# A fused adapter, feed-forward and quantised-layer kernel: the first adapter product takes picked weights of each batch's own adapter on four column tiles of TensorE

## The chip, the core and the metric

The kernel runs on one core of one Trainium2 chip. The metric is the device time of one execution in microseconds. The engines are named as in the profile: PE is TensorE's matmul, PEld its weight load (which overlaps PE), DVE is VectorE, ACT is ScalarE, POOL is GpSimd, SP is SyncE, which here only issues transfers.

## The reference

What matters here is the low-rank adapter and what it is added to. There are 32 batches of 128 tokens with 2048 features, eight adapters of rank 16, and one adapter index for each batch:

```
B_sel = B[adapter_ids]                          # (32, 16, 2048)
A_sel = A[adapter_ids]                          # (32, 2048, 16)
Bx  = einsum('bni,bri->bnr', x, B_sel)          # the product of this change
cond = einsum('bnr,bor->bno', Bx, A_sel)
```

The adapter's output goes through a permuted, 16-headed feed-forward layer (`gelu(t @ up) @ down`), is added to x, and the sum goes through a session-dependent two-layer mixer and a 6-bit dequantised 2048x2048 layer. All inputs are float32; the kernel keeps about float32 precision by splitting operands in a high and a low part, or, in the product of this change, by plain float32 matmuls.

## The kernel before

**Stages.** Stage 0 prepares tables and, for each pair of heads, the product of `up` with the adapters' A rows (`weights`, L719), split in three bfloat16 parts and stored to `g_dram`. Stage 1 is 128 steps: 4 quarters of the heads, and in each 8 groups of four batches, and in each 4 steps, one for each head. Stage 2 is the dequantised layer.

**The product of this change.** For a group g of four batches (512 tokens) the product Bx is made in four chunks c of four k tiles (128 features each). `load_chunk` (SP) brings a chunk of the transposed x in two halves `xch[h]`, each of which is loaded anew when PE has used it (`s_xcu`). `bx_chunk` (PE, L731) multiplies it by `bcol`, which holds the 16 ranks of all eight adapters side by side: 128 output rows, in PSUM bank `TY`. `bx_add` (DVE, L1237 for c = 0, L1241 else) adds the chunk to `bx_sb`, 128x512. After the fourth chunk `bx_select` (PE, L743) multiplies by `sel`, a 0/1 matrix that DVE makes for each batch (L1232), which keeps the ranks of the batch's adapter and copies them to eight places of 16 rows; ACT copies the result back to `bx_sb` (`bx_copy`, L951). It is then split in three bfloat16 parts `bxp` (DVE's `bx_parts` for groups 0 and 1, POOL's `later_bx` for groups 2 to 7: L600, L603, L606, L609) and stored to `bx_dram` (four transfers); SP loads it as `bxw` for the four steps of that group in each quarter.

**Where the chunks run.** Groups 0 and 1 are made in stage 0 (`stage0_order`, chunk by chunk between the `weights` products). Groups 2 to 7 are made in the first 24 steps of stage 1, a chunk in each step (`AHEAD` = 2 groups ahead). The other 104 steps have no chunk.

**A step on PE**, in program order: `hidden` part 0 (L769), the transposes of an earlier x1 (L858), the first half of the down product (L790), `hidden` part 1, the chunk if there is one, the second half of the down product, `turn_y` (L804), the select product in each fourth step, `load_adapters` in each fourth step (four register loads, TENSOR_LOAD, at k % 4 = 2), the mixer's two products (L823, L839). `turn_y` writes `TY`, the bank of the chunk, so with a chunk in the step it waits for `bx_add`:

```
if group is None:
    wait(pe, s_ye, v + CREDIT)
else:
    pe.wait_ge(s_bxa, HQ * group + k % HQ + 1)
```

**A step on DVE**, in program order: the mask of y (L1293), the mixer's high and low part (L1302, L1304), the low part of the first gelu (L1278), the low part of x1 (L1324), the low part of the second gelu (L1278), `bx_add`, and the sum of x and the down product (L1336). L1293 waits for ACT's `add_b2` (L1028), which waits for PE's L839. So there is a ring through the engines: L839, L1028, DVE's list up to `bx_add`, `turn_y`, L823, L839.

**A step on ACT**: the two gelus, each twice (L982, L984), the high part of x1 (L1040), the copy of the turned y (L1004), the mixer's gelu (L1013), `add_b2` (L1028).

**POOL** issues the gathers of x (`gather_x`, L554), of session weights (`gather_w`, L563) and the scatter of x1 (`scatter_x1`, L571), which waits for L1336 of its step. At its start it gathers the rows of A (L543, 16 transfers), which DVE needs after its tables (L1215). `later_bx` stands before the fourth scatter of a group.

Of the kernel before, what the change touches and what calls it, by code (L numbers as in the profile page):

```python
# [26 lines left out]
F32 = mybir.dt.float32  # L27
# [27 lines left out]
CREDIT = 1  # L55
NP = NG // 2
# [38 lines left out]
def stage0_order(chunk, select, weights):  # L95
# [3 lines left out]
    for n in range(AHEAD * HQ):  # L99
        chunk(n // HQ, n % HQ)  # L100
        for pair in pairs.get(n, ()):
            weights(pair)
        if n % HQ == HQ - 1:
            select(n // HQ)
# [8 lines left out]
def build(nc, xT, adown, bdown, up, down, w_sess, b_sess, w2, b2, qw, dense, perm, perm_row,  # L113
          adapter, session, chan_len, time_len, ident, expand, rows, out):
    with ExitStack() as top:
# [47 lines left out]
        s_up = [sem(f"up_loaded{n}") for n in range(2)]  # L163
        s_bld = sem("b_loaded")
        s_apg = sem("a_rows_loaded")
# [11 lines left out]
        s_bxe = sem("bx_copied")  # L177
        s_sel = sem("select_ready")
        s_bxs = sem("bx_selected")
# [54 lines left out]
        bcol = sb(stb, "bcol", [P, NK, P], F32)  # L234
        xch = sb(stb, "xch", [P, 2, KC // 2, GT], F32)
        bx_sb = sb(stb, "bx_sb", [P, GT], F32)
        bxp = sb(stb, "bxp", [P, 3, GT], BF16)
        sel = sb(stb, "sel", [P, GB, P], F32)
        expand_sb = sb(stb, "expand_sb", [P, P], F32)
        amask = sb(stb, "amask", [P, B], F32)  # L240
# [89 lines left out]
        SMALL = 16 * 13  # L330
# [50 lines left out]
        def store_first_bx(eng, g):  # L381

            for lo, part in ((0, 0), (32, 1), (64, 2), (96, 0)):
                eng.dma_start(bx_dram[g, lo:lo + 32, :], bxp[lo:lo + 32, part, :]).then_inc(s_bst, 16)
# [15 lines left out]
        def _(sp):  # L400
# [42 lines left out]
            for q in range(NQ):  # L443
# [12 lines left out]
                def iteration(j, par):  # L456
# [7 lines left out]
                    if not (isinstance(j, int) and it == NIT - 1):  # L464
                        last = isinstance(j, int) and j == NG // 2 - 1 and par == 1
                        load_bx((2 * j + par + 1) % NG, 1 - par, 2 * HQ * it, 0 if q or last else 64 * it)
                if q == 0:
                    load_chunk(AHEAD, 0)
                    sp.wait_ge(s_bst, 64)
# [3 lines left out]
                    sp.wait_ge(s_bst, 64 * AHEAD)  # L473
# [5 lines left out]
                if q + 1 < NQ:  # L479
                    if q == 0:  # L480
                        sp.wait_ge(s_bst1, 64 * (NG - AHEAD))
# [57 lines left out]
        def _(pool):  # L539
            pool.wait_ge(s_perm, 16)  # L540
# [6 lines left out]
            pool.wait_ge(s_tab, 1)  # L547

# [42 lines left out]
            def later_bx(g):  # L591

                if isinstance(g, int) and g == AHEAD:
                    pool.wait_ge(s_bst, 64 * AHEAD)
                else:
                    pool.wait_ge(s_bst1, 64 * (g - AHEAD))
                    pool.sem_inc(s_seen, 1)
                pool.wait_ge(s_bxe, g + 1)
# [13 lines left out]
                for lo, part in ((0, 0), (32, 1), (64, 2), (96, 0)):  # L612
# [901 lines left out]
```

## Time and profile before

| | |
|---|---|
| median of 3 runs | 2101.49 us (2100.42 to 2101.49) |
| profiled execution | 2100.84 us, its span 2099.1 us |
| PE busy | 1948.4 us, 93% of the span |
| DVE busy | 1469.6 us, 70% |
| ACT busy | 1354.7 us, 65% |
| POOL busy | 920.7 us, 44% |
| L731 PE, the chunk product | 256 records, 129.2 us busy |
| L743 PE, the select product | 64 records, 8.7 us busy |

A float32 matmul leaves two records, two passes, so four k tiles leave eight. Busy time counts overlapping records as they stand in the trace; what a group of instructions is worth is read from start to start. The span divides in stage 0 (to about 127 us), the 24 steps with a chunk (to about 386 us), the 104 without (to about 1185 us) and stage 2.

### The profile page before, as it was taken

The page shows a single profiled execution, that of the slowest core. Times are in us where ns is not written, and L with a number is a line of the kernel's source. Part 1 is how long each engine was busy: PE and PEld are TensorE (multiplying, and loading weights), DVE is VectorE, ACT ScalarE, POOL GpSimd, SP SyncE. Part 2 cuts the span into 40 slices and gives each one's busy share as a digit, 9 for nine tenths or more (in the row PEclk, how much of TensorE's full clock was granted, in tenths as well). Part 3 has the DMA queues.
Part 4 walks back from the last instruction along what each step waited for, and adds up shares of the span by engine and source line. Part 5 has one row for each costly group of instructions (what it writes and reads, how often), then busy time and mean ns, then how long its engine had stood idle before and what let it go on. Part 6 is the DMA issues. An engine that isn't in the chain of part 4 may idle for free. (4 is left out here: it accounts for less than half of the span.)

```text
span 2099.1 us, 36396 instructions
## 1 busy us (share of the span) xinstructions
PE 1948.4 (93%) x10080; PEld 1512.6 (72%) x10081; DVE 1469.6 (70%) x1968; ACT 1354.7 (65%) x1843; POOL 920.7 (44%) x860
## 2 busy tenths in 40 slices
PE   4679999999999999999999699789999999999996
PEld 1236666778888788878888587667887788778875
DVE  3545656788888888888888678888366636763677
ACT  0135556788888888888888545545665566556554
POOL 4015444465555655565555176424132413241235
PEclk7789999999999999999999999999999999999998
DMA  6965555574456545474444388557457745764575
GB/s 234 307 202 196 170 202 181 164 195 148 152 175 183 156 153 165 147 203 152 155 141 161 121 299 267 169 185 227 159 176 233 234 156 174 239 225 155 184 232 190
DMA packets 226564, 397.11 MB, mean 189 GB/s; under 512 B 24465, under 2 KB 101905, under 8 KB 223890
## 3 DMA queue, kind: packets, MB, share of 16 engines
q1 hardware_dynamic: 101488, 198.38, 30.8%
q0 software_dynamic: 46848, 152.87, 21.7%
q10 hardware_dynamic: 78114, 44.55, 7.1%
q8 instruction: 46, 0.75, 0.1%
q14 instruction: 68, 0.56, 0.1%
HBM read 285.58 MB, written 110.12 MB: 189 GB/s over the span
## 5 line engine op out<-in xcount | busy, mean ns | idle before, releaser
L912 PE MATMUL psum<-yh,qf 128*128 128x512 f32 x1792 | 710.9, 397 | 50.1 <-DVE yl L1392 25.3
L914 PE MATMUL psum<-yl,qf 128*128 128x512 f32 x1792 | 706.3, 394 | 0.0
L912 PEld LDWEIGHTS psum<-yh,qf 128*128 128x128 f32 x1792 | 341.9, 191 | 135.5 <-issue 24.9
L1084 ACT ACTIVATE qf<-qi 128x1024 fp32r<-128x1024 int8 x224 | 238.2, 1063 | 282.7 <-PE psum L914 169.9
L678 POOL TENSOR_TENSOR x1r<-x1r,zero_part 128x512 f32<-128x512 f32 x128 | 197.3, 1541 | 484.8 <-ACT zero_part L1124 390.4
L914 PEld LDWEIGHTS psum<-yl,qf 128*128 128x128 f32 x1792 | 342.0, 191 | 70.2
L790 PE MATMUL psum<-act_h,dwt 128*128 128x512 f32 x1024 | 350.7, 423 | 2.7 <-DVE act_l L1278 2.6
L1278 DVE TENSOR_TENSOR act_l<-act_raw,act_h 128x1024 fp32r<-128x1024 f32 x256 | 317.8, 1241 | 31.0 <-ACT act_raw L984 31.0
L982 ACT ACTIVATE act_h<-psum 128x1024 fp32r<-128x1024 f32 x256 | 264.8, 1034 | 21.6 <-PE psum L769 21.5
L571 POOL DMA_INDIRECT x_rows<-xt,step_x_idx x128 | 144.2, 1126 | 284.1 <-DVE xt L1336 265.8
L984 ACT ACTIVATE act_raw<-psum 128x1024 f32<-128x1024 f32 x256 | 267.3, 1044 | 0.0
L1293 DVE SCALAR_TENSOR_TENSOR y_masked<-permrow_f,time_f,y_biased 128x512 f32<-128x512 f32 (+1 forms) x128 | 99.1, 774 | 202.1 <-ACT y_biased L1028 202.1
L1013 ACT ACTIVATE act_raw<-psum,bias_v 128x512 f32<-128x512 f32 x256 | 161.9, 684 | 113.8 <-PE psum L823 109.9
L790 PEld LDWEIGHTS psum<-act_h,dwt 128*128 128x128 f32 x1024 | 175.1, 189 | 37.6 <-issue 11.2
L790 PE MATMUL psum<-act_l,dwt 128*128 128x512 f32 x512 | 201.7, 394 | 0.0
L1392 DVE TENSOR_TENSOR yl<-y_sum,yh 128x512 fp32r<-128x512 f32 x160 | 129.5, 810 | 81.5 <-ACT yh L1101 81.5
L554 POOL DMA_INDIRECT xt<-xT,step_x_idx x128 | 157.7, 1232 | 58.4 <-issue 31.7
L563 POOL DMA_INDIRECT ws<-ws_parts,step_w_idx x128 | 156.8, 1225 | 59.4 <-issue 35.5
L823 PE MATMUL psum<-x1c_h,ws 128*128 128x512 f32 x512 | 169.6, 412 | 7.6 <-issue 7.6
L769 PEld LDWEIGHTS psum<-bxw,gw 112*128 x2048 | 116.5, 98 | 82.2 <-issue 81.5
L1433 DVE SCALAR_TENSOR_TENSOR out_rows<-dense_t,dense_sb,x1r 128x512 f32<-128x512 f32 x128 | 111.7, 876 | 90.8 <-POOL x1r L678 70.0
L769 PE MATMUL psum<-bxw,gw 112*128 112x128 bf16 x2048 | 160.6, 221 | 12.4 <-DMA bxw<-bx_parts 12.3
(107 smaller groups left out, 3010.8 us busy)
## 6 DMA issues: line engine op xcount, KB each, us to landing
y_raw_a<-y_rows SPq DMA_DIRECT2D x288, 256.0 KB, 4.3
xch<-xT SPq DMA_DIRECT2D x64, 512.0 KB, 4.4
x1r<-x_rows SPq DMA_DIRECT2D x128, 256.0 KB, 4.5
out<-out_rows POOLq DMA_DIRECT2D x128, 256.0 KB, 4.1
y_rows<-y_turned ACTq DMA_DIRECT2D x120, 256.0 KB
y_raw_b<-y_rows SPq DMA_DIRECT2D x96, 256.0 KB, 4.5
gw<-g_parts SPq DMA_DIRECT2D x48, 256.0 KB, 4.6
g_parts<-gpart ACTq DMA_DIRECT2D x24, 256.0 KB, 6.4
```

The source lines that it names most:

```text
L554: nc.gpsimd.indirect_dma_start(xt[:, par, hq, :], None, xT[:], bass.IndirectOffsetOnAxis(ap=sx_idx[:, par, hq:hq + 1], axis=0)).then_inc(s ...
L678: nc.gpsimd.tensor_tensor(x1r[:, n % 4, :], x1r[:, n % 4, :], zt[:, n % 2, :], ALU.add).then_inc(s_xz, 1)
L769: mm = nc.tensor.matmul(u[:, m, b * C:(b + 1) * C], g_tile, bxw[0:KG, k // HQ, b * C:(b + 1) * C], start=True, stop=True)
L790: mm = nc.tensor.matmul(DN, dwt[:, hq, w, m, :], a[:, dn[1] % 2, m // 2, m % 2, :], start=(m == 0 and n == 0), stop=(m == MT - 1 and n == 2))
L823: mm = nc.tensor.matmul(u[:, x, :], ws[:, par, b, w, x * P:(x + 1) * P], a[:, par, b, :], start=(n == 0), stop=(n == 2))
L912: nc.tensor.matmul(psum[:, n, :], qf[:, x % QF, n * P:(n + 1) * P], yh[:, x % 4, :], start=first_mm, stop=False, skip_group_check=True)
L914: mm = nc.tensor.matmul(psum[:, n, :], qf[:, x % QF, n * P:(n + 1) * P], yl[:, x % 4, :], start=False, stop=kk == HK - 1, skip_group_check ...
L982: nc.scalar.activation(ah[:, k % 2, part, :, :], U[(k + part) % 2], ACT.Gelu)
L984: nc.scalar.activation(raw[:, part, :, :], U[(k + part) % 2], ACT.Gelu).then_inc(s_gl, 1)
L1013: a = nc.scalar.activation(raw[:, 2, x, :], U[k % 2][:, x, :], ACT.Gelu, bias=bias_v[:, x, bass.ds(b, 1)])
L1084: nc.scalar.activation(qf[:, x % QF, :], qi[:, p, kk, :], ACT.Copy).then_inc(s_qf, 1)
L1278: v.tensor_tensor(al[:, par, slot, :, :], raw[:, slot, :, :], ah[:, par, slot, :, :].bitcast(F32), ALU.subtract).then_inc(done_sem, 1)
```

## The change

The 16 ranks of each batch's own adapter are picked beforehand, by POOL, out of `bcol` into `b_selected`: four copies of 128x256 for a group (`pick_b`), each from an address that a register holds, so four register loads ahead of them. `bx_chunk` then has one matmul for each k tile and batch: stationary 128x32 (the 16 picked columns of the k tile and the 16 of the next, of which only the first 16 output rows are used), moving 128x128, output on the PSUM partitions 32b to 32b+31 of the first 128 columns of `TY`. That is column tile b of four. `bx_add` and the three-part split work on 128x128 in place of 128x512. The select product, DVE's `sel`, ACT's copy and one input are gone. The store makes the copies that `sel` made: 12 transfers for a group in place of 4, in pieces of 256 bytes in place of 1024.

```
-        bx_sb = sb(stb, "bx_sb", [P, GT], F32)
-        bxp = sb(stb, "bxp", [P, 3, GT], BF16)
+        bx_sb = sb(stb, "bx_sb", [P, C], F32)
+        bxp = sb(stb, "bxp", [P, 3, C], BF16)
...
+            def pick_b(g, ids):
+
+                par = g % 2
+                if g >= 2:
+                    pool.wait_ge(s_xcu, 2 * HQ * (g - 1))
+                for b in range(GB):
+                    pool.reg_load(b_regs[b], ids[:, g * GB + b:g * GB + b + 1])
+                for b in range(GB):
+                    a = pool.snap(b_regs[b], min_val=0, max_val=NA - 1)
+                    nc.gpsimd.tensor_copy(
+                        bsel[:, par, b, 0:NK * R].rearrange("p (k r o) -> p k r o", r=R, o=1),
+                        bcol[:].rearrange("p k (r a) -> p k r a", a=NA)[:, :, :, bass.ds(a, 1)]).then_inc(s_bpk[par], 1)
+
+            nc.gpsimd.memset(bsel[:, :, :, NK * R:], 0.0).then_inc(s_bpk[0], 1)
+            pool.wait_ge(s_bpk[0], 1)
+            pool.wait_ge(s_bid, 32)
+            pool.wait_ge(s_bld, 16)
+            pick_b(0, ad_i[0:1, :])
             pool.wait_ge(s_perm, 16)
...
             pool.wait_ge(s_apg, 16 * NK)
             pool.wait_ge(s_tab, 1)
+            ids = ad_v[0:1, :, :].rearrange("p i b -> p (i b)")
+            pick_b(1, ids)
+            pick_b(2, ids)
...
                 for hq in range(HQ):
+                    if hq == 1 and group is not None and group + 1 < NG:
+                        pick_b(group + 1, ids)
                     if hq == HQ - 1 and group is not None:
                         later_bx(group)
...
-                    mm = nc.tensor.matmul(TY, bcol[:, c * KC + k, :], xch[:, h, k % (KC // 2), :],
-                                          start=(k == 0), stop=(k == KC - 1))
+                    for b in range(GB):
+                        mm = nc.tensor.matmul(TY[32 * b:32 * b + 32, 0:C],
+                                              bsel[:, par, b, (c * KC + k) * R:(c * KC + k + 2) * R],
+                                              xch[:, h, k % (KC // 2), b * C:(b + 1) * C],
+                                              start=(k == 0), stop=(k == KC - 1))
...
-            def bx_select(g):
-
-                pe.wait_ge(s_bxa, HQ * (g + 1))
-                pe.wait_ge(s_sel, g + 1)
-                if isinstance(g, int) and g < AHEAD:
-                    wait(pe, s_bxe, g)
-                for b in range(GB):
-                    mm = nc.tensor.matmul(YP[:, b * C:(b + 1) * C], sel[:, b, :],
-                                          bx_sb[:, b * C:(b + 1) * C], start=True, stop=True)
-                mm.then_inc(s_bxs, 1)
...
-                for lo, part in ((0, 0), (32, 1), (64, 2), (96, 0)):
-                    pool.dma_start(bx_dram[bass.ds(g, 1), lo:lo + 32, :].rearrange("o p t -> (o p) t"),
-                                   bxp[lo:lo + 32, part, :]).then_inc(s_bst1, 16)
+                for b in range(GB):
+                    cols, rows_b = slice(b * C, (b + 1) * C), slice(32 * b, 32 * b + R)
+                    for copy in range(2):
+                        pool.dma_start(bx_dram[g, 0:96, cols].rearrange("(x c r) t -> c r x t", x=3, c=2)[copy],
+                                      bxp[rows_b, :, :]).then_inc(s_bst1, 16)
+                    pool.dma_start(bx_dram[g, 96:128, cols].rearrange("(c r) t -> r c t", c=2),
+                                  bxp[rows_b, 0, :].rearrange("p (o t) -> p o t", o=1).broadcast_to([R, 2, C])).then_inc(s_bst1, 16)
```

The same change shows in the order of PE's instructions at the end of a step of a group's fourth chunk. Before, from the chunk product (L731) through the second half of the down product (L790) and `turn_y` (L804) to the mixer:

```order
L731 MATMUL psum<-xch,bcol 128x512 x4
L790 MATMUL psum<-act_h,dwt 128x512 x2
L790 MATMUL psum<-act_l,dwt 128x512
L790 MATMUL psum<-act_h,dwt 128x512 x2
L790 MATMUL psum<-act_l,dwt 128x512
L804 MATMUL psum<-ident_sb,y_masked 128x128 x4
L738 ISA
L743 MATMUL psum<-bx_sb,sel 128x128 x4
L815 REGISTER_ALU
L823 MATMUL psum<-x1c_h,ws 128x512 x2
```

Now the same place reads, where L768 is the chunk product, L820 the down product, L834 `turn_y` and L853 the mixer:

```order
L768 MATMUL psum<-xch,b_selected 32x128 x16
L820 MATMUL psum<-act_h,dwt 128x512 x2
L820 MATMUL psum<-act_l,dwt 128x512
L820 MATMUL psum<-act_h,dwt 128x512 x2
L820 MATMUL psum<-act_l,dwt 128x512
L834 MATMUL psum<-ident_sb,y_masked 128x128 x4
L845 REGISTER_ALU
L853 MATMUL psum<-x1c_h,ws 128x512 x2
```

Four matmuls of 512 columns have become sixteen of 128, at the same place, and nothing stands any more between `turn_y` and the mixer.

On POOL the first stretch of stage 1 and the end of stage 0 are shown, where L571 is the scatter of x1 (`x_rows`) and L554 the gather of x. Before, from the gather of the A rows to the first split of a group:

```order
L543 DMA arow<-adown,perm_sb 128x128 x16
L550 COPY step_x_idx<-x_idx 128x4
L554 DMA xt<-xT,step_x_idx 128x512 x4
L550 COPY step_x_idx<-x_idx 128x4
L554 DMA xt<-xT,step_x_idx 128x512 x4
L559 COPY step_w_idx<-w_idx 128x4
L563 DMA ws<-ws_parts,step_w_idx 128x512 x4
L571 DMA x_rows<-xt,step_x_idx 16384x512 x3
L600 CAST bxp<-bx_sb 128x512
```

Now three groups are picked ahead of the first gather of x (the first of them ahead of the gather of A), where L566 is that gather of A and L551 the register loads; from the first pick to the second:

```order
L551 TENSOR_LOAD ad_i x4
L553 ISA
L554 COPY b_selected<-bcol 128x256
L553 ISA
L554 COPY b_selected<-bcol 128x256
L553 ISA
L554 COPY b_selected<-bcol 128x256
L553 ISA
L554 COPY b_selected<-bcol 128x256
L566 DMA arow<-adown,perm_sb 128x128 x16
L551 TENSOR_LOAD ad_v x4
```

The gather of A has moved behind four register loads and four copies, and the gathers of x (now L580) behind eight more of each.

## Rows read from the trace of the kernel before

**Rows 1.** Stages by window: busy of PE, PEld, DVE, ACT, POOL, clock, DMA share, GB/s

```profile
131.00:386.00 255.00, 241.71 (x1238) 161.46 (x1237) 151.93 (x207) 143.07 (x188) 109.80 (x116) 1.00 0.55 183
386.00:1185.00 799.00, 794.57 (x5098) 637.00 (x5097) 659.43 (x856) 699.51 (x960) 444.69 (x395) 1.00 0.54 162
```

**Rows 2.** Groups by line and form, 165 to 390 us: busy us, mean ns

```profile
L769 PE MATMUL psum<-bxw,gw 112*128 112x128 bf16 x320 | 24.9, 221 | 0.0
...
L743 PE MATMUL psum<-bx_sb,sel 128*128 128x128 f32 x40 | 5.4, 278 | 0.5 <-DVE bx_sb L1241 0.5
L743 PEld LDWEIGHTS psum<-bx_sb,sel 128*128 128x128 f32 x40 | 4.9, 192 | 0.9 <-DVE bx_sb L1241 0.9
```

**Rows 3.** Timeline of PE, a step with a chunk and one without: start, us

```profile
258.90 0.62 PE L769 MATMUL psum<-bxw,gw 112*128 112x128 bf16 x8
259.36 3.65 PE L731 MATMUL psum<-xch,bcol 128*128 128x512 f32 x8
...
264.25 0.60 PE L804 MATMUL psum<-ident_sb,y_masked 128*128 128x128 f32 x4
...
404.38 0.62 PE L769 MATMUL psum<-bxw,gw 112*128 112x128 bf16 x8
406.29 0.60 PE L804 MATMUL psum<-ident_sb,y_masked 128*128 128x128 f32 x4
```

**Rows 4.** Timeline of DVE in four steps with a chunk

```profile
246.83 1.65 DVE L1302 CAST mixer_h<-act_raw 128x1024 fp32r<-128x1024 f32 x1
252.53 0.69 DVE L1237 COPY bx_sb<-psum 128x512 f32<-128x512 f32 x1
258.29 0.69 DVE L1302 CAST mixer_h<-act_raw 128x1024 fp32r<-128x1024 f32 x1
263.05 0.69 DVE L1241 TENSOR_TENSOR bx_sb<-bx_sb,psum 128x512 f32<-128x512 f32 x1
273.89 0.69 DVE L1241 TENSOR_TENSOR bx_sb<-bx_sb,psum 128x512 f32<-128x512 f32 x1
286.88 0.87 DVE L1232 TENSOR_SCALAR sel<-expand_sb,amask 128x128 f32<-128x128 f32 x4
287.66 0.68 DVE L1241 TENSOR_TENSOR bx_sb<-bx_sb,psum 128x512 f32<-128x512 f32 x1
```

**Rows 5.** Timeline of PE behind the chunk in the same steps

```profile
253.36 0.63 PE L804 MATMUL psum<-ident_sb,y_masked 128*128 128x128 f32 x4 [0.42 <-DVE bx_sb L1237]
275.08 0.60 PE L804 MATMUL psum<-ident_sb,y_masked 128*128 128x128 f32 x4
277.59 0.72 PE L823 MATMUL psum<-x1c_h,ws 128*128 128x512 f32 x2 [1.91 <-issue]
288.49 0.63 PE L804 MATMUL psum<-ident_sb,y_masked 128*128 128x128 f32 x4 [0.23 <-DVE bx_sb L1241]
288.95 1.06 PE L743 MATMUL psum<-bx_sb,sel 128*128 128x128 f32 x8
289.77 0.70 PE L823 MATMUL psum<-x1c_h,ws 128*128 128x512 f32 x2
```

**Rows 6.** Timeline of DVE and PE in an early step, before the mixer runs

```profile
172.91 1.23 DVE L1278 TENSOR_TENSOR act_l<-act_raw,act_h 128x1024 fp32r<-128x1024 f32 x1 [1.41 <-ACT act_raw L984]
175.83 0.69 DVE L1336 TENSOR_TENSOR xt<-xt,psum 128x512 f32<-128x512 f32 x1 [0.64 <-PE psum L790]
176.57 0.66 PE L858 MATMUL psum<-ident_sb,xt 128*128 128x128 f32 x4 [0.32 <-DVE xt L1336]
```

**Rows 7.** Windows late in stage 0, columns as in rows 1

```profile
81.30:95.80 14.50, 8.94 (x16) 3.31 (x15) 6.84 (x9) 2.05 (x2) 0.00 (x0) 0.76 1.00 343
95.80:112.80 17.00, 8.48 (x12) 3.30 (x12) 6.77 (x11) 1.02 (x1) 0.00 (x0) 0.70 1.04 279
```

**Rows 8.** DMA issues of stage 0: KB each, median us to landing

```profile
bcol<-bdown SPq DMA_DIRECT2D x1, 0.5 KB, 6.5
```

**Rows 9.** Groups on POOL, 131 to 386 us: busy us, mean ns, idle before and what ended it

```profile
L571 POOL DMA_INDIRECT x_rows<-xt,step_x_idx x23 | 24.9, 1083 | 103.7 <-DVE xt L1336 101.4 <-issue 2.3
...
L613 POOL DMA_DIRECT2D bx_parts<-bxp x20 | 10.4, 528 | 4.2 <-POOL bxp L609 3.6
```

More of the change, by code:

```diff
@@ L55 @@
 CREDIT = 1
+BXS = 16 * 3 * GB
 NP = NG // 2
@@ L102, in stage0_order @@
             weights(pair)
-        if n % HQ == HQ - 1:
+        if select and n % HQ == HQ - 1:
             select(n // HQ)
@@ L163, in build @@
         s_up = [sem(f"up_loaded{n}") for n in range(2)]
+        s_bid = sem("adapter_ids_loaded")
         s_bld = sem("b_loaded")
+        s_bpk = [sem(f"b_picked{n}") for n in range(2)]
         s_apg = sem("a_rows_loaded")
@@ L539, in _ @@
         def _(pool):
+            b_regs = [pool.alloc_register(f"picked{b}") for b in range(GB)]
+            def pick_b(g, ids):
[14 more added lines that the diff above has]
+            pick_b(0, ad_i[0:1, :])
             pool.wait_ge(s_perm, 16)
@@ L654, in _ @@
                 pair(0)
-                with pool.Fori(1, NG // 2 - 1) as j:
-                    pair(j)
+                if q == 0:
+                    for j in range(1, NG // 2 - 1):
+                        pair(j)
+                else:
+                    with pool.Fori(1, NG // 2 - 1) as j:
+                        pair(j)
                 if q == NQ - 1:
@@ L709, in _ @@
         def _(pe):
-            pe.wait_ge(s_bld, 16)
             def weights(g):
@@ L833, in mixer_out @@
                         wait(pe, s_yb, v)
-                    if group is not None and k % HQ == HQ - 1:
-                        pe.wait_ge(s_bxe, group + 1)
                     n = 0
@@ L875, in step @@
                         turn_y()
-                    if group is not None and k % HQ == HQ - 1:
-                        bx_select(group)
                     if k % HQ == HQ // 2:
@@ L927, in _ @@
         def _(act):
-            for dst, src in ((ad_i, adapter), (rows_sb, rows), (expand_sb, expand), (se_i, session),
+            for dst, src in ((ad_i, adapter), (rows_sb, rows)):
+                act.dma_start(dst[:], src[:]).then_inc(s_bid, 16)
+            for dst, src in ((se_i, session),
                              (cl_i, chan_len), (tl_i, time_len), (ident_sb, ident), (b2_sb, b2)):
@@ L1046, in step @@
                         copy_turned()
-                    if group is not None and k % HQ == HQ - 1:
-                        bx_copy(group)
                     if m1:
@@ L1227, in bx_add @@
                 n = HQ * g + c
-                if c == HQ - 1:
-                    wait(dve, s_bxs, g)
-                    for b in range(GB):
-                        a = v.tensor_scalar(sel[:, b, :], expand_sb[:], amask[:, bass.ds(g * GB + b, 1)], None, ALU.mult)
-                    a.then_inc(s_sel, 1)
                 if c == 0:
```

56 lines of the change are left out of this document (27 added, 29 removed).

## The prediction

> **What bounds the kernel now.** I read the busy shares by stage first. In the 24 steps with a chunk PE is busy 241.7 of 255 us, at full clock (2.4 GHz), DVE 60% and ACT 56%; in the 104 steps without, PE is busy 794.6 of 799 us [rows 1]. So the chunk lies on PE, and PE is what the steps are short of. The change touches the 24 steps and stage 0; the 104 steps and stage 2 do the same work as before.
>
> Then the timeline of PE gives the chunk's price. From `hidden` part 1 to `turn_y` a step with a chunk takes 264.25 - 258.90 = 5.35 us, one without 406.29 - 404.38 = 1.91 us [rows 3]. The chunk costs 3.44 us, 0.43 us for each of its eight passes.
>
> Then I asked what ends `turn_y`'s wait, because it needs `bx_add`, and DVE is in a ring with PE. The timeline of DVE says that DVE is nearly as late as PE. In the step of rows 3 `bx_add` starts at 263.05, without any idle time before it [rows 4], while PE comes to `turn_y` at 264.25; with its 0.69 us and 0.15 us of handing over (287.66 + 0.68 to 288.49, where `turn_y` did wait for it [rows 4, 5]) DVE would allow 263.89. In the step of c = 0 and in that of c = 3, `turn_y` already waits for `bx_add`, 0.42 and 0.23 us [rows 5]. A faster chunk thus gains only what DVE's list allows.
>
> **The chunk product.** 32 passes of 128 columns take the place of eight of 512. What a pass of 128 columns costs is seen in the select product: eight in 1.06 us, the last one 0.28 long, so one starts each (1.06 - 0.28) / 7 = 0.111 us [rows 2, 5]. Three cases follow:
> - One tile after another: 32 x 0.111 = 3.55 us, no gain at all, as four quarter-sized matmuls stream as many columns as one whole.
> - Neighbouring tiles side by side. A matmul's two passes use the same tile, so the second waits for the first, but it can run beside the first pass of the next tile: 16 x 0.111 + 0.11 = 1.9 us.
> - All four side by side would be 8 x 0.111 = 0.9 us, but the pace of small matmuls holds it up: `hidden` starts eight in 0.62 us, the last 0.22 long, one each 0.057 us [rows 2, 3], and 32 x 0.057 = 1.8 us.
>
> The last two agree. To 1.9 I add the array running empty ahead of and behind the chunk, at most the 0.28 - 0.11 = 0.17 us by which a pass outlasts its turn, twice: 2.2 us for a chunk, a gain of 1.2 us on PE. The Trainium skill (TensorE: Matmul & The Clock Gate, Part 3) gives 2.38 times the rate for three column tiles; by that, as an estimate, the chunk would take 3.44 / 3, some 1.2 us, and for the reason below the step would be no shorter. The trace of before has no column tile, so none of this is shown here.
>
> **What a step gains, mixer running.** `bx_add` on 128 columns: DVE's four `sel` products of 128x128 take 0.87 us, less than 0.29 each, and the sum is as small [rows 4]. With it `turn_y` can start 0.29 + 0.15 = 0.44 us after `bx_add` starts:
> - c = 1: 263.05 + 0.44 = 263.49 against 264.25, a gain of 0.76. PE could give 1.24.
> - c = 0: 252.53 + 0.44 = 252.97 against 253.36, 0.39.
> - c = 2: 273.89 + 0.44 = 274.33 against 275.08. But behind `turn_y` stand four register loads that begin when its wait ends; L823 starts at 277.59, after 1.91 us idle "issue". That is 277.59 - (273.89 + 0.69 + 0.15) = 2.86 us behind the wait's end. In future 274.33 + 2.86 = 277.19, 0.40.
> - c = 3: `sel` is gone from DVE, so `bx_add` starts at 286.88, and `turn_y` at 287.32 against 288.49, 1.17. The select product between `turn_y` and the mixer, 288.95 to 289.77, is gone too: 0.82. Together 1.99 [rows 4, 5].
>
> Sum 3.54 us for four steps; 16 of the 24 steps are of this kind: 14.2 us. PE's chunk may be up to 2.4 us (3.44 less the largest gain on the ring, 1.0 after its present wait) before these numbers shrink.
>
> **The early steps**, before the mixer, have a shorter ring: the sum L1336, L858, the down product and `hidden`, ACT's gelu, DVE. DVE ends the low part at 172.91 + 1.23 = 174.14; then 0.29 and L1336's 0.69, and L858 at 175.2 against 176.57 [rows 6]. PE gives 1.24. So 1.2 us in each of six steps, less the second, for which I count nothing because the queues are still busy with stage 0's transfers, is 6; the two fourth steps add 0.9 and 2.0, the first step 1.2 of its own, together 10 us.
>
> **Stage 0.** Its last three chunk products stand in series with waits for `up`. Each takes 3.44 us at full clock, about 4.9 at the granted 0.70 [rows 7], and about half in future. That would be 6 to 7 us, but the DMA queues are busy 1.00 and 1.04 of these windows [rows 7] and hold every byte that still must come. POOL's moved steps: the first pick waits for `bcol`, the second load that SP issues, which lands 6.5 us after its issue [rows 8], then come four register loads and four copies, about 5 us; so PE starts some 3 us later, and the gather of A is through some 12 us later, still behind DVE's tables, which DVE needs first. The gathers of x, eight of 256 KB, move behind the third pick, which waits for group 0's last chunk; they leave a window in which PE waits for x and enter a fuller one. I take 5 us of gain, with 0 and 12 as bounds.
>
> **POOL and the stores.** For a group POOL gains eight transfers at 0.53 us and some pause [rows 9], 4.5 us, register loads as on PE, 2 to 3 us, and four copies of 256 strided elements. Between the nearest rows, a scatter issue of 1.08 us above and nothing below, I take 0.6 each. It loses three quarters of the split. That makes 6 to 9 us more in a period in which it waits 101.4 / 255 of the time for L1336 [rows 9], 17 us of four steps. It stays covered; above 17 us more it would be the bound. What POOL does cost is DVE's time: in the c = 0 step L1302 took 1.65 us in place of 0.69 while POOL's split ran [rows 4]. The shorter split gives that back, the picks may take it in another step: I let the two cancel.
>
> **Sum.** 14 + 10 + 5 = 29 us off the profiled 2100.84, which is 0.65 below the median: 2071 us, and as much for the median.
>
> **The rivals.**
> - *No overlap of tiles* (the array takes one tile's pass at a time). The chunk is 3.55 + 0.33 = 3.9 us. Steps of c = 0, 1, 2 lose up to 0.4, that of c = 3 gains 0.82 + 0.23 - 0.45; early steps lose 0.4 each. Sum about 0 to 3 us lost in stage 1, 0 to 4 gained in stage 0: 2095 to 2104, I say 2100. For it speaks that nothing in this trace runs two matmuls side by side.
> - *Weight loads that do not hide*, the one on the other side. In column tiling a load would have to wait until the running pass is out. A load of 128 columns takes 0.19 us in the select product [rows 2], where it hides, since a pass starts each 0.111 us; for 32 columns between a quarter of it and all. A pass then starts each 0.16 to 0.30 us, the chunk is 5.1 to 9.6 us, 24 steps lose 1.7 to 6.2 each less 6 for the select product: 2135 us or more. It decides from a chunk of 3.7 us on. The Trainium skill (the same page, Part 3, The mechanism) says that loads overlap running matmuls only when the row group differs, and column tiles share theirs. Against it the select product, whose loads share all rows with the running pass and hide.
> - *Half the gain*: POOL's copies hold L1302 or `bx_add` in two steps of each group, or stage 0 gives nothing, because the queues are full there: 2083 to 2094.
> - *More than that*: stage 0 gains 12 and a little from a ring that tightens: 2056 to 2060.
>
> **How the numbers follow.** Forecast, 2060 to 2083: 0.58. More gain: 0.05. Half the gain: 0.13. No overlap: 0.16. Loads that do not hide: 0.08. The range 2056 to 2100 takes all but the slow end and half of the no-overlap case. Within 0.2%, which is 4.2 us and about what a measurement tells from nothing: most of no overlap, 0.13; slower 0.09; faster 0.78.
>
> **What the changed profile would show.** From the first matmul of a chunk to the down product behind it, 1.8 to 2.4 us if tiles overlap in pairs, 3.5 or more if not. `turn_y` waiting for `bx_add` in every step of groups 2 to 7. The 24 steps with a chunk in some 231 us in place of 255. Stage 1 starting at 115 to 127 us. POOL's copies below 1.1 us. The prediction is wrong if the chunk is above 2.6 us, if DVE's list is held by POOL's copies, or if stage 0 ends later than before.

## The result, and the profile after

The changed kernel takes 2075.48 us (median of 4 runs, 2073.03 to 2076.89) against 2101.49 us (2100.42 to 2105.14): a ratio of 0.9863, 95% interval 0.9847 to 0.9880, 26 us less where the sum of the prediction had 29. The profiled executions took 2073.03 and 2100.84 us, with spans of 2071.3 and 2099.1. Two executions far slower than all others, 4791.61 us for mid_pick below and 2927.41 us for the kernel before beside it, are left out of the ratios and move the medians by about 0.5 us; nothing here explains them.

The first view is again that of the windows, now cut at the events that bound the stages: stage 0, the 24 steps with a chunk, the 104 without, stage 2. The columns are those of [rows 1]. Of the changed kernel:

```profile
0.00:114.80 114.80, 39.28 (x288) 17.39 (x289) 46.61 (x107) 11.39 (x10) 36.17 (x43) 0.80 0.89 290
114.80:352.40 237.60, 195.07 (x1775) 147.76 (x1776) 132.62 (x183) 142.98 (x184) 135.03 (x177) 0.94 0.59 200
352.40:1157.30 804.90, 799.38 (x5112) 640.57 (x5113) 659.70 (x858) 700.59 (x962) 449.93 (x404) 1.00 0.54 160
1157.30:2071.30 914.00, 840.98 (x3612) 682.52 (x3610) 606.89 (x789) 495.27 (x680) 343.47 (x317) 0.97 0.64 205
```

And of the kernel before, cut at the same events:

```profile
0.00:126.30 126.30, 64.84 (x113) 26.33 (x114) 52.91 (x116) 12.57 (x12) 24.35 (x30) 0.76 0.83 268
126.30:383.10 256.80, 243.51 (x1238) 161.80 (x1239) 151.60 (x207) 145.37 (x189) 110.52 (x117) 0.99 0.55 183
383.10:1185.60 802.50, 798.07 (x5119) 640.16 (x5120) 660.53 (x857) 701.31 (x963) 446.23 (x396) 1.00 0.53 161
```

Stage 0 is 11.5 us shorter, the 24 steps 19.2 us, the rest 2.9 us longer. Two things are to be seen in the second row of the changed kernel. PE is busy 195 of 237.6 us where it was busy 243.5 of 256.8: it has lost 48 us of work and the stage only 19 us of time. And the granted clock is 0.94 where it was 0.99.

The groups by form in that window (busy us, mean ns, idle before) give the product itself:

```profile
L768 PE MATMUL psum<-xch,b_selected 128*32 128x128 f32 x768 | 27.9, 288 | 6.2 <-POOL b_selected L554 5.5 <-DMA xch<-xT 0.8
L768 PEld LDWEIGHTS psum<-xch,b_selected 128*32 128x32 f32 x768 | 20.6, 114 | 9.2 <-issue 5.7 <-DMA xch<-xT 1.0
L834 PE MATMUL psum<-ident_sb,y_masked 128*128 128x128 f32 x61 | 9.7, 280 | 21.2 <-DVE bx_sb L1255 16.5 <-DVE bx_sb L1251 4.7
```

The last row is the new wait: `turn_y` (L834) stands 21.2 us for `bx_add`, which was 0.42 and 0.23 us a step, in two steps of four [rows 5]. The timeline of PE shows both in an ordinary step, `hidden` part 1 (L799), the chunk, `turn_y`, the transposes of x (L886), then the next step's:

```profile
225.75 0.62 PE L799 MATMUL psum<-bxw,gw 112*128 112x128 bf16 x8
226.30 1.08 PE L768 MATMUL psum<-xch,b_selected 128*32 128x128 f32 x32
...
230.31 0.63 PE L834 MATMUL psum<-ident_sb,y_masked 128*128 128x128 f32 x4 [1.33 <-DVE bx_sb L1251]
...
233.98 0.60 PE L886 MATMUL psum<-ident_sb,xt 128*128 128x128 f32 x4
...
240.39 0.63 PE L834 MATMUL psum<-ident_sb,y_masked 128*128 128x128 f32 x4 [1.32 <-DVE bx_sb L1255]
```

All 32 passes fit in 1.08 us; the chunk of [rows 3] took 3.65. Without its wait `turn_y` would start at 228.98, 3.23 us behind `hidden`; a step without a chunk has 1.91 there [rows 3], so a chunk costs PE 1.32 us in place of 3.44. DVE's timeline of the same step says why PE waits:

```profile
224.46 0.75 DVE L1307 SCALAR_TENSOR_TENSOR y_masked<-permrow_f,time_f,y_biased 128x512 f32<-128x512 f16 x1 [3.79 <-ACT y_biased L1051]
...
225.14 0.69 DVE L1316 CAST mixer_h<-act_raw 128x1024 fp32r<-128x1024 f32 x1
225.86 1.23 DVE L1318 TENSOR_TENSOR mixer_l<-act_raw,mixer_h 128x1024 fp32r<-128x1024 f32 x1
227.01 1.22 DVE L1292 TENSOR_TENSOR act_l<-act_raw,act_h 128x1024 fp32r<-128x1024 f32 x1
228.14 0.68 DVE L1338 TENSOR_TENSOR x1c_l<-psum,x1c_h 128x512 fp32r<-128x512 f32 x1
228.74 1.22 DVE L1292 TENSOR_TENSOR act_l<-act_raw,act_h 128x1024 fp32r<-128x1024 f32 x1
229.87 0.28 DVE L1251 COPY bx_sb<-psum 128x128 f32<-128x128 f32 x1
```

DVE waits 3.79 us for the biased y, which comes from the mixer behind the last `turn_y`, then works without a pause to `bx_add`. That is the ring of the prediction, 10.08 us long (230.31 to 240.39), and PE has 1.33 us of idle time in it.

Every fourth step does not keep to that. There the register loads stand between `turn_y` and the mixer; PE's timeline and the windows of this step and the one ahead of it:

```profile
250.47 0.63 PE L834 MATMUL psum<-ident_sb,y_masked 128*128 128x128 f32 x4 [1.33 <-DVE bx_sb L1255]
253.40 1.22 PE L853 MATMUL psum<-x1c_h,ws 128*128 128x512 f32 x2 [2.30 <-issue]
...
256.12 0.63 PE L867 MATMUL psum<-mixer_h,w2h 128*128 128x512 f32 x1
256.55 0.63 PE L867 MATMUL psum<-mixer_h,w2l 128*128 128x512 f32 x1
```

```profile
240.39:250.47 10.08, 8.75 (x81) 6.73 (x81) 6.25 (x10) 6.70 (x9) 7.30 (x8) 1.00 0.87 288
250.47:259.43 8.96, 6.66 (x25) 4.94 (x25) 0.45 (x1) 2.38 (x4) 3.85 (x6) 0.62 0.57 203
```

From `turn_y` to L886 this step takes 8.96 us where the ordinary one takes 3.67. 2.30 of that is the gap. Most of the rest is the clock: the granted share is 0.62, so most of this stretch ran at 1.2 GHz, and the products of L867 start 0.43 us apart. In the four such steps (8.96, 7.2, 7.9 and 5.5 us) the excess over 3.67 adds up to 14.9 us. Read from start to start, 8.9 of it is the later start of the mixer (2.93 us behind `turn_y` in this step, 0.38 in the ordinary one), and the other 6.0 the slower clock. The fourth of these steps has the same wait and a gap of 1.55 us, and its clock did not fall:

```profile
340.47:345.95 5.48, 3.93 (x25) 3.02 (x25) 0.45 (x1) 2.13 (x4) 2.46 (x3) 1.00 0.91 337
```

Before, the gap of [rows 5] was there as well, but not the wait ahead of it, and the window behind it reads 1.00:

```profile
275.08:280.50 5.42, 3.51 (x18) 2.59 (x17) 0.69 (x1) 1.73 (x3) 0.97 (x1) 1.00 0.74 271
```

Last, one chunk waits for its picked weights. PE's timeline and POOL's, at group 4:

```profile
180.65 1.94 PE L768 MATMUL psum<-xch,b_selected 128*32 128x128 f32 x32 [5.48 <-POOL b_selected L554]
```

```profile
174.62 1.23 POOL L597 DMA_INDIRECT x_rows<-xt,step_x_idx  x1 [0.30 <-issue]
175.85 4.65 POOL L554 COPY b_selected<-bcol 128x256 f32 x4
```

### The profile page after: what moved, and what is told of

Its sections match the earlier page's. It is cut to its first block and busy times, and to the rows that moved or that the text cites. A ratio compares the mean times of both kernels' runs of the same rounds, so it can differ in the third digit from the quotient of the medians.

```text
span 2071.3 us, 37802 instructions
## 1 busy us (share of the span) xinstructions
PE 1874.7 (91%) x10784; PEld 1488.2 (72%) x10785; DVE 1445.8 (70%) x1935; ACT 1350.2 (65%) x1835; POOL 964.6 (47%) x941
## 5 line engine op out<-in xcount | busy, mean ns | idle before, releaser
L820 PE MATMUL psum<-act_h,dwt 128*128 128x512 f32 x1024 | 346.3, 419 | 2.6 <-DVE act_l L1292 2.6
L820 PE MATMUL psum<-act_l,dwt 128*128 128x512 f32 x512 | 202.8, 396 | 0.0
L820 PEld LDWEIGHTS psum<-act_h,dwt 128*128 128x128 f32 x1024 | 174.7, 191 | 31.5 <-issue 4.9
L580 POOL DMA_INDIRECT xt<-xT,step_x_idx x128 | 160.7, 1255 | 58.3 <-issue 31.9
L799 PEld LDWEIGHTS psum<-bxw,gw 112*128 x2048 | 118.0, 99 | 91.2 <-issue 90.2
L799 PE MATMUL psum<-bxw,gw 112*128 112x128 bf16 x2048 | 162.6, 222 | 20.0 <-DMA bxw<-bx_parts 16.5
L853 PE MATMUL psum<-x1c_h,ws 128*128 128x512 f32 x512 | 171.4, 416 | 7.9 <-issue 7.9
```

The lines of the kernel that those rows point to most:

```text
L580: nc.gpsimd.indirect_dma_start(xt[:, par, hq, :], None, xT[:], bass.IndirectOffsetOnAxis(ap=sx_idx[:, par, hq:hq + 1], axis=0)).then_inc(s ...
L799: mm = nc.tensor.matmul(u[:, m, b * C:(b + 1) * C], g_tile, bxw[0:KG, k // HQ, b * C:(b + 1) * C], start=True, stop=True)
L820: mm = nc.tensor.matmul(DN, dwt[:, hq, w, m, :], a[:, dn[1] % 2, m // 2, m % 2, :], start=(m == 0 and n == 0), stop=(m == MT - 1 and n == 2))
L853: mm = nc.tensor.matmul(u[:, x, :], ws[:, par, b, w, x * P:(x + 1) * P], a[:, par, b, :], start=(n == 0), stop=(n == 2))
```

## The experiments

Each ratio is to the kernel before, run on the same chip.

**one_tile.** The same instructions, all on column tile 0. It leaves the separation of the batches out: their four products are summed in the same rows, and one more matmul at the start fills the bank.

```
-                        mm = nc.tensor.matmul(TY[32 * b:32 * b + 32, 0:C],
+                        mm = nc.tensor.matmul(TY[0:32, 0:C],
...
-                                              start=(k == 0), stop=(k == KC - 1))
+                                              start=(k == 0 and b == 0), stop=(k == KC - 1 and b == GB - 1))
```

> All sixteen matmuls of a chunk go to column tile 0 and are summed there over the four batches, so the product is not the reference's; the number of matmuls, their sizes, the waits and DVE's work stay (one extra matmul at the start fills the bank). Theory 'four tiles run side by side': now the 32 passes follow each other at 0.107 to 0.111 us, the chunk takes 3.5 us from first to last start in place of 0.8, PE again decides the steps, and the time is 2105 to 2115 us. Rival 'narrow matmuls are quick by themselves': the chunk stays at 1.1 us and the time at 2075.

2091.48 us, ratio 0.9945 (0.9928 to 0.9962). PE's timeline:

```profile
226.36 0.62 PE L802 MATMUL psum<-bxw,gw 112*128 112x128 bf16 x8
226.91 3.68 PE L771 MATMUL psum<-xch,b_selected 128*32 128x128 f32 x32
...
232.03 0.60 PE L837 MATMUL psum<-ident_sb,y_masked 128*128 128x128 f32 x4
```

On one tile a pass starts each (3.68 - 0.28) / 31 = 0.110 us, the select product's pace; on four each (1.08 - 0.28) / 31 = 0.026 us. In the single records of this chunk on four tiles the passes start in groups of four, about 7 ns apart, and the next group follows 0.109 us later, the pace of the one tile. So the tiles do run side by side, all four. The chunk costs 232.03 - 226.36 - 1.91 = 3.76 us, a little more than the old one. The forecast time was nevertheless missed, on the low side by 14 us: without any overlap the change still brings some 12 us. The windows place it: stage 0 is 119.1 us, the 24 steps are 250.7, so 7.2 and 6.1 us shorter than before. There the select product and the large copies out of PSUM are gone, the gathers of x are late in stage 0, and the clock of the 24 steps stays at 0.99; no run parts the first two. The overlap itself is worth the other 16 us (medians). This also corrects a rival of the prediction: without overlap it had 2100 us.

**tiles_in_turn.** In each half chunk all matmuls of batch 0, then all of batch 1, and so on:

```
-                for k in range(KC):
...
-                    for b in range(GB):
+                for h in range(2):
+                    for b in range(GB):
+                        for k in range(h * (KC // 2), (h + 1) * (KC // 2)):
```

> The same sixteen matmuls, but in each half of a chunk all of batch 0's, then all of batch 1's, and so on, so that neighbours in the program use the same tile. Theory 'matmuls start in program order': the four passes of a tile in a half follow each other, only the last overlaps the next tile's first, the chunk takes 26 x 0.107 = 2.8 us, and the time is 2090 to 2100. Rival 'each tile works off its own list and the order does not matter': the chunk stays at 1.1 us and the time at 2075.

2076.23 us, ratio 0.9877 (0.9860 to 0.9893). PE's timeline:

```profile
127.82 1.12 PE L767 MATMUL psum<-xch,b_selected 128*32 128x128 f32 x32
```

Four passes in a row for one tile do not hold up those for the next. Had each pass waited for the start of the one before it, each of the eight runs of four would take 3 x 0.110 + 0.026 us, 2.8 us for the chunk. As forecast by the rival, the order of the code does not matter here.

**add_first.** `bx_add` ahead of the second gelu's low part, on DVE:

```
+                if group is not None:
+                    bx_add(group, k % HQ)
                 if now and group is not None:
                     dve.wait_ge(s_gl, 2 * s + 2)
                     low(k % 2, 1, s_gs)
-                if group is not None:
-                    bx_add(group, k % HQ)
```

> DVE does bx_add ahead of the low part of the second gelu in the 24 steps with a chunk, where the chunk is done long before. Theory 'the ring over DVE bounds the step': turn_y loses its wait of 1.33 us, a mixer step takes 8.8 us in place of 10.1, and the time falls by 15 to 22 us, to 2053 to 2060. Rival 'DVE's whole list or ACT is as late': the wait moves to the next down product or to the transposes of x1, and the time stays above 2070.

2058.60 us, ratio 0.9793 (0.9772 to 0.9814): as expected. In the ordinary steps the wait is 0.28 us in place of 1.33, the step 8.96 to 9.04 in place of 10.08:

```profile
235.48 0.63 PE L834 MATMUL psum<-ident_sb,y_masked 128*128 128x128 f32 x4 [0.28 <-DVE bx_sb L1255]
...
244.44 0.63 PE L834 MATMUL psum<-ident_sb,y_masked 128*128 128x128 f32 x4 [0.19 <-DVE bx_sb L1255]
```

The register loads still leave gaps (6.4 us in four). In three of the four the clock stays up, as in the window from the last `turn_y` on, which holds a gap of 1.63 us. In the other, with a wait of 0.26 and a gap of 1.59 us, it fell, and `turn_y` to L886 took 7.11 us in place of 5.5 to 5.6:

```profile
244.44:253.00 8.56, 6.93 (x66) 5.46 (x70) 3.99 (x6) 5.13 (x8) 6.24 (x7) 1.00 0.97 322
...
282.67:289.78 7.11, 5.52 (x25) 4.02 (x25) 1.59 (x2) 2.12 (x4) 5.09 (x7) 0.76 0.89 294
```

So a gap of about this size with hardly a wait ahead of it seldom lowers the clock, and a wait of 1.3 us ahead of it mostly does. Over the runs of this document that keep the gap, it fell in 13 of 16 steps with that wait (the changed kernel, tiles_in_turn, picks_early, x_first; gaps of 1.5 to 2.4 us) and in 2 of 16 without (the kernel before, one_tile, add_first, before_x_late; gaps of 0.6 to 2.2 us). The second of these two, in before_x_late, has no wait at all and a gap of 1.96 us:

```profile
270.56:278.00 7.44, 5.48 (x25) 4.00 (x24) 0.69 (x1) 2.12 (x4) 0.97 (x1) 0.77 0.71 229
```

What decides a single case no run shows.

**picks_early.** The pick for group g + 2 right behind the stores of group g, that for group 3 still in stage 0:

```
                     if hq == HQ - 1 and group is not None:
                         later_bx(group)
+                        if group + 2 < NG:
+                            pick_b(group + 2, ids)
```

> POOL picks group g + 2 right behind the stores of group g, ahead of the gathers, in place of group g + 1 behind the first scatter; group 3 is picked before stage 1. Theory 'a pick is late once': the wait of 5.5 us of group 4's first chunk for b_selected goes, and the low clock behind it, 5 to 8 us less: 2067 to 2070. Rival 'the gathers or bxw behind the pick are then late by as much': 2075.

2078.14 us, ratio 0.9872 (0.9853 to 0.9890): no gain, near the rival's 2075. The wait for `b_selected` is gone, and another stands at the same place. DVE's timeline, then PE's:

```profile
186.42 0.29 DVE L1252 COPY bx_sb<-psum 128x128 f32<-128x128 f32 x1 [5.50 <-POOL bxp L636]
```

```profile
186.86 1.09 PE L835 MATMUL psum<-ident_sb,y_masked 128*128 128x128 f32 x4 [7.15 <-DVE bx_sb L1252]
```

The first copy of group 4 into `bx_sb` waits for POOL's split of group 3, and that stands behind 12 DMA stores, the moved pick, four gathers of x, four of w and the scatters.

**loads_late**, in the changed kernel, and **before_loads_late**, the same edit in the old one:

```
-                    if k % HQ == HQ // 2:
-                        load_adapters(2 * i + (k // HQ + 1), 1 - k // HQ)
                     if m1:
                         mixer_hidden()
                     if m2:
                         mixer_out()
+                    if k % HQ == HQ // 2:
+                        load_adapters(2 * i + (k // HQ + 1), 1 - k // HQ)
```

> After, but the register loads for the next adapters' down and up weights stand behind the two mixer products of the step and no longer between the turn of y and the first of them. Theory: the wait of 1.33 us for bx_add ahead of the turn of y leaves these loads no time to hide, the gap of 1.6 to 2.4 us behind the turn follows, and both together pull the granted clock down to 1.2 GHz for the rest of the step (steps of 7.2 to 9.0 us from the turn of y to the next transposes where others take 3.7). Then four gaps (7.9 us in all) and the slow stretches (about 7 us) go: 2058 to 2065. Rival A: the loads take the same time wherever they stand on the engine, the gap only moves behind the second mixer product and the clock falls there: 2072 to 2078. Rival B: the gap moves but is shorter than what lowers the clock: 2064 to 2072.

> The same move of the register loads in the kernel before. There the gap behind the turn of y was about 1.9 us in each c=2 step and the granted clock stayed at 0.99. Theory: without the wait for bx_add in front, the gap costs only itself; moving the loads gives at most 4 to 6 times 1.9 us, 2090 to 2098, clearly less than what the same edit gives in the changed kernel. Rival: the gap moves along, 2099 to 2103. If this edit gives as much here as in the changed kernel, the clock has no part in it.

2061.66 us, ratio 0.9811 (0.9790 to 0.9833), and 2092.77 us, ratio 0.9957 (0.9942 to 0.9972): 13.8 us off the changed kernel and 9.4 off the old one. PE in the changed kernel, and the window of the step that read 0.62 above:

```profile
249.65 0.63 PE L834 MATMUL psum<-ident_sb,y_masked 128*128 128x128 f32 x4 [1.32 <-DVE bx_sb L1255]
250.03 0.71 PE L853 MATMUL psum<-x1c_h,ws 128*128 128x512 f32 x2
```

```profile
249.65:259.85 10.20, 9.22 (x81) 6.99 (x81) 6.35 (x10) 6.89 (x9) 4.04 (x6) 1.00 0.73 229
```

Both times are in the range of the theory. The gap is gone. Behind the mixer the loads cost 0.4 us here (the L799 there is 0.99 us long in place of 0.62) and 0 to 0.4 in the four steps, and the ring covers that: the next `turn_y` waits 0.98 us in place of 1.32. Why they cost less there no run shows by itself; PE has the mixer's 2.9 us of products to run meanwhile. The wait of 1.32 us is still there, and the clock reads 1.00, in all four steps of this kind: a wait of this length alone did not lower it.

How much of the saving is the clock's, the times do not settle. By medians the two edits differ by 4.4 us, by the ratios by 2 us, and either is within the uncertainty of the runs. The 24 steps of the traces went from 237.6 to 225.2 us and from 256.8 to 248.9, which is 12.4 and 7.9. Their difference of 4.5 us is near the 6.0 us read as clock above, but each is of a single execution.

**x_first**, the third pick of stage 0 behind the x gathers instead of ahead of them, and **before_x_late**, the old kernel with its x gathers held back:

```
             pick_b(1, ids)
-            pick_b(2, ids)
...
             gather_x(1, 1, 2)
+            pick_b(2, ids)
```

```
             pool.sem_inc(s_ph1, 1)
+            pool.wait_ge(s_xcu, 7)
             gather_x(0, 0, 1)
```

> After, but the third of the picks of stage 0 (group 2) stands behind the x gathers of the first steps instead of ahead of them. Stage 0 took 114.8 us in the changed kernel, 119.1 with all passes on one column tile, 126.3 before. Theory: the other half of the gain in stage 0 comes from the order of the transfers (the A gather and the x gathers 12 us later, so the x chunks and up weights come first). Then gathers moved 5 to 10 us earlier again give part of it back: stage 1 starts at 117 to 121, 2076 to 2082. Rival: the order of these gathers does not matter, the gain in stage 0 is that of the narrow copies out of PSUM and of the small passes: stage 1 starts at 114 to 116, 2073 to 2077.

> The kernel before, whole, except that POOL issues the x gathers of the first two groups of steps only when seven half chunks of x are used (about 56 us instead of 42.5). Theory (from the changed kernel, where the same gathers 5 to 15 us earlier cost 9 us of stage 0): the order of these transfers is most of the gain in stage 0, so the old kernel has it without the new product too: stage 1 starts at 118 to 121 instead of 126.3, 2093 to 2097. Rival: it needs the short chunks as well, since TensorE is late by then in the old kernel: stage 1 starts at 124 to 128, 2099 to 2104.

x_first: 2084.56 us, ratio 0.9923 (0.9902 to 0.9944). Its x gathers begin at 41.8 us in place of 55.4, and stage 1 at 124.0 in place of 115.0. PE's timeline and a window of it, and the same window of the changed kernel:

```profile
57.08 1.08 PE L768 MATMUL psum<-xch,b_selected 128*32 128x128 f32 x16 [3.42 <-DMA xch<-xT]
60.43 1.08 PE L768 MATMUL psum<-xch,b_selected 128*32 128x128 f32 x16 [2.27 <-DMA xch<-xT]
```

```profile
70.00:85.00 15.00, 8.58 (x41) 3.38 (x40) 7.07 (x9) 2.05 (x2) 0.00 (x0) 0.72 0.55 182
```

```profile
70.00:85.00 15.00, 8.28 (x40) 3.20 (x40) 8.07 (x11) 2.05 (x2) 0.00 (x0) 0.72 0.93 326
```

The changed kernel has this chunk at 53.36 us without a wait. The early gathers take the queues while the chunk's x is wanted, and 20 us later the queues are half empty (0.55). x_first is thus missed on the slow side: the order of the gathers is worth more than the theory had. before_x_late: 2100.89 us, ratio 0.9976 (0.9963 to 0.9988), its gathers at 53.1 us in place of 42.5, stage 1 at 122.35 us in place of 126.30. The start of stage 1 lies between the two forecasts, the time in that of the rival: late gathers give 4 us with the old product and 9 with the new one.

**add_loads** (both moves in the changed kernel) and **before_both** (both in the old one). Their edits are those shown above.

> Both moves in the changed kernel: bx_add ahead of the second gelu's low part on VectorE, and the register loads behind the mixer products on TensorE. bx_add first alone gave 2058.6. Theory (two bounds one behind the other): the step is then bound by neither, the gap and the slow stretches go as well: 2045 to 2052. Rival: with the wait of turn_y already down to 0.2 to 0.6 us the clock no longer falls as deep, so only the gaps (6.4 us) are left to gain, or nothing where they move: 2052 to 2058.

> The kernel before with both moves, bx_add ahead of the second gelu's low part and the register loads behind the mixer products. With the loads alone it gave 2092.8. Theory: in the old kernel TensorE's own 3.4 us for the chunk bounds the step, and the turn of y waits for bx_add in one step of four only (0.4 us), so bx_add first brings 0 to 2 us more: 2090 to 2093, and the new product with both moves (2047.8) is then worth 42 to 45 us instead of the 26 us that it shows alone. Rival: the ring bounds the old kernel as well, by more than that wait shows: 2080 to 2088.

2047.83 us, ratio 0.9756 (0.9734 to 0.9779), and 2090.58 us, ratio 0.9925 (0.9901 to 0.9949). Both as expected. In the old kernel PE now waits nowhere in the step and takes 10.84 us for it, for PE's own work; the step of the changed kernel takes 8.96. PE's timeline of before_both, a chunk and `turn_y` in two steps:

```profile
301.22 3.65 PE L731 MATMUL psum<-xch,bcol 128*128 128x512 f32 x8
306.10 0.60 PE L804 MATMUL psum<-ident_sb,y_masked 128*128 128x128 f32 x4
...
316.94 0.60 PE L804 MATMUL psum<-ident_sb,y_masked 128*128 128x128 f32 x4
```

**mid_pick** is add_loads with each later pick between the x gathers and the w gathers, **two_sums** is mid_pick with `bx_sb` in two buffers (and, to make room, one pad of 16 columns behind the picked weights of a group in place of one for each batch):

```
                     gather_x(it + 2, par, 2 * it + 4)
+                    if group is not None and group + 2 < NG:
+                        pick_b(group + 2, ids)
```

```
-        bx_sb = sb(stb, "bx_sb", [P, C], F32)
+        bx_sb = sb(stb, "bx_sb", [P, 2, C], F32)
...
-                    wait(dve, s_bsp, g)
+                    wait(dve, s_bsp, g - 1)
```

> The changed kernel with both moves (2047.8) and each later pick between the x gathers and the w gathers of the group before, instead of behind one more set of w gathers and a scatter. Theory: the one wait of the first chunk of group 4 for its picked weights (4.49 us there) goes, as the copies come 6 us earlier, and the w gathers behind them are still in time: 2042 to 2045. Rival: POOL is late by as much with everything behind it, and the turn of y waits for bx_sb (which waits for POOL's split) or the mixer for its weights: 2047 to 2056.

> mid_pick (2061.2), with the sum of the chunks (bx_sb) in two buffers by turns, so that VectorE's first copy of a group waits for POOL's split of the group before the last one and no longer for that of the last. Room for it is made by giving the four batches' picked weights one pad of 16 columns at their end instead of one each. Theory: what stood in the way at group 4 was one buffer, filled again only when POOL had split group 3 (its split starts at 183.2, behind gathers and scatters); the wait of 6.93 us at the turn of y goes, with the slow clock behind it, and so does the pick's wait: 2043 to 2049. Rival: POOL is late for everything at this place, and the next thing in its order (the w gathers, the bx stores, the scatter that frees x) makes TensorE wait by as much: 2054 to 2062.

mid_pick: 2061.18 us, ratio 0.9776 (0.9748 to 0.9805), slower than add_loads, by 13 us in the medians and 4 by the ratios, and slower than both its forecasts. two_sums: 2041.91 us, ratio 0.9700 (0.9668 to 0.9733), the best of all and 1 us below its forecast. `turn_y` of group 4 in mid_pick, and then in two_sums:

```profile
185.72 1.08 PE L836 MATMUL psum<-ident_sb,y_masked 128*128 128x128 f32 x4 [6.93 <-DVE bx_sb L1253]
```

```profile
183.18 0.63 PE L836 MATMUL psum<-ident_sb,y_masked 128*128 128x128 f32 x4 [0.21 <-DVE bx_sb L1253]
```

One buffer stood behind the late pick, and a moved pick could only trade the one wait for the other. But that is not all that parts these two runs. In mid_pick the moved picks of the three groups behind also fall into DVE's mixer step, which they hold up each time, and `turn_y` behind it waits. DVE's timeline, POOL's and PE's:

```profile
240.47 3.81 DVE L1320 TENSOR_TENSOR mixer_l<-act_raw,mixer_h 128x1024 fp32r<-128x1024 f32 x1
```

```profile
240.65 2.54 POOL L554 COPY b_selected<-bcol 128x256 f32 x4
```

```profile
246.36 0.63 PE L836 MATMUL psum<-ident_sb,y_masked 128*128 128x128 f32 x4 [2.77 <-DVE bx_sb L1257]
```

L1320 otherwise takes 1.22 us. From `turn_y` of group 4 to the end of the 24 steps mid_pick takes 147.8 us and two_sums, whose picks fall elsewhere, 136.7; of the 16.5 us between the traces' 24 steps, 11 lie there and the other 5.4 up to that `turn_y`. The three held steps (7.6 us) and a lower clock behind two of them (3.5 us) make these 11. So most of the difference is not the late pick of group 4. Whether the second buffer or chance put the picks elsewhere no run shows; two_sums without the moved picks was not run.

## Why the prediction was right, point by point

- **The overlap**: right that there is one, wrong in its size. I took 2.2 us for a chunk, from tiles in pairs and from a floor of 0.057 us for the start of a small matmul. The passes start each 0.026 us, the third case (8 x 0.111 = 0.9 us) without its floor was the right one, the down product starts 1.01 us behind the chunk and not 1.8 to 2.4, and the chunk costs 1.32 us. The floor was read from `hidden`, whose eight matmuls (112x128) stand on no column tile of 32 columns; what holds them up does not hold four tiles up. The Trainium skill (TensorE: Matmul & The Clock Gate, Part 3) has 2.38 times for three tiles and moving operands of 512 columns; four tiles and 128 columns here give 3.76 / 1.32 = 2.8 times by what the chunk costs the step. The sentence of the Trainium skill (the same page, Part 3, The mechanism) that loads overlap running matmuls only where the row group differs, beside which the section also has a background weight buffer, stood with a rival of mine and does not hold here: 32 loads and 32 passes of the same rows take 1.08 us. Which way these loads took no run shows.
- **The ring**: right, and it is why the wrong size cost nothing in the ordinary steps. From one `turn_y` to the next, c = 1 gained 10.89 - 10.08 = 0.8 us (forecast 0.76) and c = 2 gained 10.83 - 10.08 = 0.75 (0.75 ahead of the register loads). c = 0 gained 2.3, forecast 0.39 + 0.82 = 1.21: the step of DVE's list that took 1.65 us in every c = 0 step before, while POOL's split ran, takes 0.69 us again (L1316), now that the split is a quarter; once, at group 4, it takes 1.16 beside a pick. I had let these two cancel.
- **The register loads**: the step that failed. I let the four loads follow at a fixed 2.86 us and gain 0.4, and c = 3 gain 1.99. Instead the step from c = 2 to c = 3, 13.41 us before, takes 14.5, 15.1, 14.2 and 11.9 us. The gap stayed (7.9 us in four), and with the wait of 1.33 us in front of it the clock fell in three of the four, which I had at none: 6.0 us. What c = 0 gained more, this lost again: groups 5 to 7 take 132.1 us in place of 142.1, 3.3 us for four steps where the sum had 3.54. The total of this term was right by luck, by two errors that cancel.
- **The early steps**: 8.19 us before (one of them in [rows 6]), 6.61 after, 1.6 us each in place of 1.2. I had capped the gain at PE's 1.24, which was the mis-sized chunk; the ring alone gave 1.37 by the rows, and 1.58 was measured.
- **POOL**: copies of 0.60 us as taken, up to 1.16 beside other work. That it stays covered was right for the scatters and wrong once, 5.5 us at group 4. The cover of 17 us was a mean, and there is none where gathers, split and pick fall together. The 24 steps gave 19.2 us and not 24; the wait is of the size of what is missing, but that it is the cause is argued and not shown, as picks_early took it away and gained nothing. That POOL's copies can hold DVE for 2.6 us, which I named as a sign of being wrong, did not happen in this kernel (there they cost DVE 0.4 us in each of two instructions at group 4) but did in mid_pick three times and in add_first once.
- **Stage 0**: 11.5 us, at the upper bound of 0 to 12, where I took 5. I named the x gathers as moved into a fuller window and gave them no gain. x_first shows that taking their late place away costs 9 us of it. Short chunks with early gathers (x_first) gave 2.3 us, late gathers with long chunks 4.0 (before_x_late, the old product) and 7.2 (one_tile): each needs the other for the whole.
- **The sum**: 19.2 + 11.5 less 2.9 us behind the 24 steps, which I had at nothing and for which no run gives a cause. That is 27.8 us in the traces against 29, and so near partly by luck: the 24 steps gave 5 us less than forecast, stage 0 gave 6.5 more. (2100.84 less 29 is 2071.84; the forecast has it as 2071.)

## What to carry to other kernels

A faster product is worth what the next engine in the ring allows. Here the product gave back 2.1 us a step and the ring let 0.75 through; one instruction moved on DVE and four register loads moved on PE made the same change worth 43 us by the medians of before_both and add_loads, 36 by their ratios, in place of 26 to 29. Look where a new wait meets an old gap: with both the clock fell to 1.2 GHz for some us in 13 of 16 steps, with the gap and hardly a wait in 2 of 16. And when a step on an engine with a full queue is moved and the wait only changes its name, look for the single buffer behind both, and for the other engine's instruction that the moved step now meets.

## What was unexpected of the hardware

- Small products on four column tiles (stationary 128x32, moving 128x128, float32 in two passes) start in groups of four, a group each 0.109 us, so one pass each 0.026 us, against 0.110 on one tile, whatever their order in the code, and their loads hide.
- Four register loads ahead of the mixer leave PE idle 1.5 to 2.4 us in either kernel; behind the mixer's products they cost 0 to 0.4 us in the changed one.
- A wait of 1.33 us and a gap of 2.30 us with four transposes between them came with a granted clock of 0.62 over 9 us, the same wait with a gap of 1.55 once with 1.00; a wait of 1.32 us alone with 1.00; a gap of 1.96 us alone once with 0.77.
- Four copies of 128x256 on POOL that began 0.2 us into a DVE instruction with two inputs in SBUF (L1320) made it 3.81 us long in place of 1.22.
- Eight indirect gathers of 256 KB, 14 us earlier, made stage 0 9 us longer.
